# Eight places for expert results, all dispatch rounds ahead of the additions, and a join by loads and VectorE

### What is the reference?

```python
scores = jax.nn.softmax(x2d @ wg_router.T, axis=-1)
topk_w, topk_idx = jax.lax.top_k(scores, TOP_K)                 # TOP_K = 6, E = 32
C = CAP_FACTOR * (T * TOP_K // E)                               # 384
...
xe = jnp.zeros((E, C, D), x2d.dtype).at[flat_idx, safe_pos].add(x_rep)
g = jnp.einsum('ecd,edf->ecf', xe, w_gate)
u = jnp.einsum('ecd,edf->ecf', xe, w_up)
ye = jnp.einsum('ecf,efd->ecd', jax.nn.silu(g) * u, w_down)
y_tok = ye[flat_idx, safe_pos] * vmask
y = jnp.sum(y_tok.reshape(T, TOP_K, D) * topk_w[..., None], axis=1)
sh = jax.nn.silu(x2d @ ws_gate) * (x2d @ ws_up) @ ws_down
return y + sh                                                   # added to x
```

### What does the change do?

The ring of results `y` grows from 3 to 8. A new tile `owner` holds the rows' indices in a ring of 16, copied out of the loaded rows by VectorE; the additions read it, and a place in the ring of loaded rows is free once ScalarE has weighed the expert. All six rounds of the dispatch go ahead of the first addition. The join at the end is done by loads of both arrays to the SBUF, four VectorE additions and four stores.

```diff
--- before.py
+++ after.py
@@ -1636,7 +1636,7 @@
 
 
 
-    WRING, XRING, YRING = 4, 6, 3
+    WRING, XRING, YRING, KEPT = 4, 6, 8, 16
     SENT = 8 - TOP1
     EARLY = TOP1 - 1
     CW = D + 1
@@ -1650,6 +1650,7 @@
         e_h, e_l = sb("e_h", [P, WRING, W1E], F32R), sb("e_l", [P, WRING, W1E], F32R)
         x_raw = sb("x_raw", [P, XRING, SLOTS, ROW1])
         slot_of = sb("slot_of", [P, TT, 8], I32)
+        owner = sb("owner", [P, KEPT, SLOTS, 1], I32)
 
         norm = Norm(nc, net, "n3", mem, full=True, xc=row[:, :, 0:D])
         norm.full = only_early("xn", [P, DC, T])[:, :, :]
@@ -1718,6 +1719,13 @@
         def adds(n):
             return combined[n % 2], 16 * SLOTS * (n // 2 + 1)
 
+        def by_tile(ap):
+            return ap.rearrange("(i p) d -> p i d", p=P)
+
+        def sums(j):
+
+            return x_loaded[j], 16 * (len(range(j, EXP1, XRING)) + 2)
+
         def turned_bank():
             return ps[:, 0:DC, 0:CAPACITY]
 
@@ -1745,7 +1753,7 @@
                     if n < TOP1:
                         sp.wait_ge(dispatched[n], 16 * TT)
                     if n >= XRING:
-                        sp.wait_ge(*adds(n - XRING))
+                        sp.wait_ge(y_weighed, n - XRING + 1)
                     sp.dma_start(x_raw[:, n % XRING, :, :], slots_of(n)).then_inc(x_loaded[n % XRING], 16)
 
                 load_slots(0)
@@ -1760,9 +1768,14 @@
                     if n + RAW - 1 < EXP1:
                         load_weights(n + RAW - 1)
                 sp.wait_ge(x_stored, 16 * (TT // 2))
-                for n in (EXP1 - 2, EXP1 - 1):
-                    sp.wait_ge(*adds(n))
-                sp.wait_ge(merged, 16)
+                for parity, (to, src) in enumerate(((net.x[:, :, :], out), (row[:, :, 0:D], net.second))):
+                    sp.wait_ge(*adds(EXP1 - 2 + parity))
+                    for j in range(TT // 2):
+                        sp.dma_start(to[:, 2 * j:2 * j + 2, :], by_tile(src)[:, 2 * j:2 * j + 2, :]).then_inc(x_loaded[j], 16)
+                for j in range(TT // 2):
+                    sp.wait_ge(merged, j + 1)
+                    sp.dma_start(by_tile(out)[:, 2 * j:2 * j + 2, :], net.x[:, 2 * j:2 * j + 2, :]).then_inc(x_stored, 16)
+                sp.wait_ge(x_stored, 16 * TT)
 
             @block.tensor
             def _(pe):
@@ -1956,7 +1969,7 @@
                     elif n == 0:
                         pool.wait_ge(x_stored, 16 * (TT // 2))
                     for b in range(SLOTS):
-                        which = x_raw[:, n % XRING, b, D:D + 1].bitcast(I32)
+                        which = owner[:, n % KEPT, b, :]
                         nc.gpsimd.indirect_dma_start(out=net.second if n % 2 else out, out_offset=bass.IndirectOffsetOnAxis(ap=which, axis=0),
                                                      in_=y[:, n % YRING, b, :], in_offset=None, bounds_check=T - 1,
                                                      oob_is_err=False, compute_op=ALU.add).then_inc(combined[n % 2], 16)
@@ -1964,16 +1977,10 @@
                 pool.wait_ge(consts, 69)
                 pool.wait_ge(routed, 2)
                 pool.wait_ge(net.slots_empty, 16 * (EXP1 // 8) + 16)
-                for k in range(2):
+                for k in range(TOP1):
                     dispatch(k)
-                for n in range(EXP1 + 2):
-                    if n + 2 < TOP1:
-                        dispatch(n + 2)
-                    if n >= 2:
-                        combine(n - 2)
-                for n in (EXP1 - 2, EXP1 - 1):
-                    pool.wait_ge(*adds(n))
-                nc.gpsimd.dma_start(out, net.second, accum_op=ALU.add, max_dma_last_dim=4096).then_inc(merged, 16)
+                for n in range(EXP1):
+                    combine(n)
 
             @block.vector
             def _(dve):
@@ -2047,6 +2054,9 @@
 
                 def low_slots(n):
                     dve.wait_ge(x_high, n + 1)
+                    if n >= KEPT:
+                        dve.wait_ge(*adds(n - KEPT))
+                    nc.vector.tensor_copy(owner[:, n % KEPT, :, :], x_raw[:, n % XRING, :, D:CW].bitcast(I32))
                     nc.vector.tensor_tensor(x_l[:, n % 2, :, :], turned_bank(), x_h[:, n % 2, :, :].bitcast(F32),
                                             ALU.subtract).then_inc(x_split, 1)
 
@@ -2076,6 +2086,10 @@
                         nc.vector.tensor_tensor(act[:, s, 0, :], ps[:, 3, 0:CAPACITY], silu[:, s, 0, :], ALU.mult).then_inc(timed, 1)
                     if n < EARLY:
                         low_slots(n + 1)
+                for j in range(TT // 2):
+                    dve.wait_ge(*sums(j))
+                    pair = net.x[:, 2 * j:2 * j + 2, :]
+                    nc.vector.tensor_tensor(pair, pair, row[:, 2 * j:2 * j + 2, 0:D], ALU.add).then_inc(merged, 1)
 
 
 def program(nc, dram, out, upto=99):
```

### Where does the old version spend its time?

One profiled execution on the slowest core, in us unless ns is written; L12 is line 12 of the kernel. 1 busy time (PEld: TensorE's weight loads), 2 busy tenths in 40 slices (PEclk: granted clock), 3 DMA queues, 4 the chain that ended last, 5 costly groups with the idle time before them and its releaser, 6 DMA issues. The chain is left out here.

```text
span 1171.1 us, 18000 instructions
## 1 busy us (share of the span) xinstructions
PE 1050.8 (90%) x6224; PEld 893.7 (76%) x6224; DVE 738.4 (63%) x1247; ACT 608.8 (52%) x1026; POOL 627.4 (54%) x407
## 2 busy tenths in 40 slices
PE   5899999999999999999995899978869777999990
PEld 5788888888888888888884765645658767999990
DVE  4877755777657776576755744565885444777760
ACT  3666643666436665466633434425324245888770
POOL 1665533646227562366412267742324777888884
PEclk9999999999999999999997999988997888999996
DMA  4000000000001694000002246621200667878863
GB/s 169 1 27 1 19 1 3 28 1 18 1 3 48 194 208 92 1 1 1 1 1 74 95 136 220 216 75 32 73 5 31 208 200 208 207 202 218 216 117 46
DMA packets 46792, 99.57 MB, mean 85 GB/s; under 512 B 13073, under 2 KB 29014, under 8 KB 45040
## 3 DMA queue, kind: packets, MB, share of 16 engines
q1 hardware_dynamic: 30304, 84.02, 23.4%
q0 software_dynamic: 16400, 14.39, 6.7%
HBM read 83.88 MB, written 37.17 MB: 103 GB/s over the span
## 5 line engine op out<-in xcount | busy, mean ns | idle before, releaser
L411 POOL TENSOR_TENSOR at_prob<-at_prob,at_inv_sum 128x1024 f32<-128x1024 f32 x128 | 243.8, 1907 | 285.2 <-DVE at_inv_sum L635 285.2
L600 ACT ACTIVATE at_pt_h<-ps 128x512 fp32r<-128x512 f32 x256 | 139.2, 596 | 148.5 <-PE ps L526 148.5
L685 DVE TENSOR_TENSOR at_pt_l<-ps,at_pt_h 128x512 fp32r<-128x512 f32 x256 | 164.6, 685 | 60.7 <-ACT at_pt_h L600 60.5
L674 DVE TENSOR_REDUCE at_neg_max<-ps 128x1 f32<-128x1024 f32 x128 | 156.1, 1220 | 39.6 <-PE ps L40 39.2
L567 ACT ACTIVATE at_prob<-ps,at_neg_max 128x1024 f32<-128x1024 f32 x128 | 143.7, 1123 | 18.1 <-DVE at_neg_max L674 18.1
L526 PE MATMUL ps<-ident,at_prob 128*128 128x128 f32 x1024 | 133.8, 274 | 3.8 <-POOL at_prob L411 3.8
L526 PEld LDWEIGHTS ps<-ident,at_prob 128*128 128x128 f32 x1024 | 120.0, 141 | 21.0 <-POOL at_prob L411 4.7
L38 PE MATMUL ps<-at_k_h,at_q_h 128*128 128x512 f32 x256 | 108.9, 425 | 0.0
L40 PE MATMUL ps<-at_k_h,at_q_l 128*128 128x512 f32 x256 | 100.7, 393 | 0.0
L38 PE MATMUL ps<-at_pt_h,at_v_h 128*128 128x512 f32 x256 | 100.5, 392 | 0.0
L39 PE MATMUL ps<-at_k_l,at_q_h 128*128 128x512 f32 x256 | 100.4, 392 | 0.0
(11 more groups left out here) (290 smaller groups left out, 2566.7 us busy)
## 6 DMA issues: line engine op xcount, KB each, us to landing
e_raw<-in_we SPq DMA_DIRECT2D x32, 624.0 KB, 5.5
f_cw_row<-cw SPq DMA_DIRECT2D x32, 512.0 KB, 4.9
slots<-in_empty SPq DMA_DIRECT2D x4, 3468.0 KB, 61.2
f_x_raw<-slots SPq DMA_DIRECT2D x32, 433.5 KB, 4.2
f_e_raw<-in_we SPq DMA_DIRECT2D x32, 128.0 KB, 2.8
at_wq_raw<-in_wq SPq DMA_DIRECT2D x4, 512.0 KB, 3.3
at_wo_raw<-in_wo SPq DMA_DIRECT2D x4, 512.0 KB, 3.3
x<-in_x SPq DMA_DIRECT2D x2, 512.0 KB, 4.4
```

Source lines behind the costliest of these rows:

```text
L411: nc.gpsimd.tensor_tensor(prob[:, t % RING, :], prob[:, t % RING, :], inv_sum[:, t:t + 1].broadcast_to([P, T]), ALU.mult).then_inc(normed, 1)
L600: nc.scalar.activation(pt_h[:, e[1] % PT, :], turned(e[1]), ACT.Copy).then_inc(pt_high, 1)
L674: nc.vector.tensor_reduce(neg_max[:, t:t + 1], slot(n, start), AX.XY, ALU.max, negate=True).then_inc(maxed, 1)
L685: nc.vector.tensor_tensor(pt_l[:, e[1] % PT, :], turned(e[1]), pt_h[:, e[1] % PT, :].bitcast(F32), ALU.subtract).then_inc(pt_split, 1)
```

### How long did it take before?

| | before |
|---|---|
| median of 3 runs (range) | 1175.19 us (1174.88 to 1180.13) |
| profiled execution: its time, its span | 1173.23 us, 1171.1 us |
| the stage of the change begins | about 874 us |
| 900 to 950 us: TensorE busy, GpSimd busy, granted clock | 37.13 us, 38.48 us, 0.90 |
| 950 to 1000 us | 39.41 us, 40.31 us, 0.83 |
| 1000 to 1050 us | 49.57 us, 41.94 us, 1.00 |
| 1050 to 1100 us | 49.74 us, 42.54 us, 1.00 |
| 1140 to 1150 us (10 us) | 3.01 us, 8.35 us, 0.91 |
| VectorE busy, 1000 to 1050 us | 35.98 us |
| addition to `out`, to `second`: count, mean | 48 at 1.698 us, 48 at 1.677 us |
| dispatch: count, mean | 48 at 1.058 us |

### What was predicted before the run?

GpSimd's sequence of indirect DMAs (48 dispatches, 96 additions) was taken to bound the kernel, with TensorE second. From 1175.2 us: minus 2 (waits), plus 1 (tail), minus 0.5 (slow additions), about 1173.5 us; range 1166.5 to 1180.5.

### Did it help?

Faster: a run takes 0.65% less time than it did.

| | before | after |
|---|---|---|
| median (range, runs) | 1177.03 us (1174.88 to 1180.78, 10) | 1170.31 us (1163.77 to 1173.39, 10) |
| ratio, 95% interval | | 0.9935 [0.9915, 0.9954] |
| profiled execution: its time, its span | 1173.23 us, 1171.1 us | 1170.14 us, 1168.3 us |
| first dispatch starts | 897.07 us | 899.35 us |
| first dispatch to the end of the last addition | 258.4 us | 256.9 us |

The change makes the kernel 6.7 us faster, 0.65%. The profiled execution of before was a lucky one: 3.8 us under its median and faster than each of the ten runs, while that of after lies at its median. So the two spans differ by 2.8 us only, and the 2.3 us that after has lost when the dispatch starts come from stages that the change doesn't touch.

The account below looks back on a forecast made before the run.

Parts of the forecast that it names:

- some 4.5 us to the end of the span: At the kernel's end before the change: the time from the old join's landing to the end of the span.
- the tail lose about 1 us: After the last addition: the new join's ending costs about 1 us of the 2 us gained on GpSimd.
- The term for the new join: After the last addition: 1 MB load about 7 us, last VectorE sum 0.7 us, last store about 3 us: 10.7 us.
- The 7 us for 1 MB of the second array: In the new join: loading 1 MB of the second array takes about 7 us, estimated from 4.4 us for 512 KB.
- 9 to 10 us of the join with its issue: At the end before the change: the old join's time including its issue, compared with 10.7 us for the new one.
- The order is neutral on GpSimd: On GpSimd: putting dispatch round 5 first delays the first addition by 10.7 us and frees the same 10.7 us behind it.
- some 2 us: On GpSimd: gain from its few real waits, such as 1.55 us for ScalarE's result before 986.83 us.
- 0.5 us of fewer slow additions: On GpSimd: 0.5 us gained by fewer slow additions, once VectorE's weight splitting ends earlier.
- TensorE end near 1134 us: On TensorE: with eight places for results it may run some 6 to 10 us ahead, but this shortens no addition.
- VectorE's copy of the indices is off the path: On VectorE: the copy of the indices is tiny and off the path of GpSimd's indirect DMAs.
- The feared stretching of landings into steady waits: At the additions: landings stretch past 6 us per pair; 0.2 us more per expert gives about 1181 us; slower had chance 0.12.
- The case given the best chance, within 0.5%: Whole kernel: time within 0.5% of before, chance 0.66, against 0.22 for faster and 0.12 for slower.

### Why was the prediction right in its range and wrong in its sum?

**The main cause: 3.9 of the 6.7 us are the end of the program after a DMA of GpSimd's queue.** The kernel before joined its two arrays by one accumulating DMA that GpSimd issued as the last act. In three profiles of kernels with that join its last traffic was followed by 5.1 to 5.5 us of nothing, of which SyncE waited 4.3 us at the end of the stage's block (in a fourth, where a further load ran meanwhile, 2.2 us). In five profiles of kernels whose last transfers are SyncE's stores that wait is 0.2 us, and the silence 0.8 to 0.9 us. Three comparisons carry it:

- With the new join alone put into the kernel before, it took 1172.78 us against 1176.67 us, and the time from the end of the last addition to the end of the span was 11.6 us, where two profiles of before have 15.3 and 15.7 us (five profiles with the new join have 10.9 to 13.2 us). With the rest of the change but the old join it took 1173.93 us.
- With the changed kernel's four last stores issued from GpSimd's queue, it took 1176.22 us against 1169.41 us, and the wait at the block's end was 4.8 us, with no DMA that adds.
- With one more load behind the old join, SyncE issued that load 0.1 us after the join's landing, and the span still ended 4.6 us after that landing, as in the three profiles without the load (4.5 us each). So the landing is known at once, and what takes the time is the closing of the block once GpSimd's queue has been the last to work. What happens in that closing no run shows. In the changed kernel that queue's last landing, at about 1159.2 us, lies 9 us ahead of the end, and the closing is hidden.

In the Trainium skill, "DMA: Bandwidth & Descriptors", section "SWDGE vs HWDGE vs iDMA", accumulation during a DMA is tied to GpSimd's software path. No run here tried it from another queue; if so, the old join could not have been moved, and giving up the addition in the DMA is the price of ending on SyncE's queue. The same page of the Trainium skill, section "Anatomy of one DMA — SWDGE (gpsimd) path", names a fixed cost of about 2 us per DMA for setup and completion; the 4.3 us here come behind a landing that SyncE had already seen, and are not in it.

**The step that failed: "some 4.5 us to the end of the span" were carried over to the new tail.** The forecast took the 4.5 us behind the join's landing as a fixed end of every execution and so had the tail lose about 1 us. From the last landing that SyncE waits for to the end of the span it was 4.3 us before and 0.2 us after. The term for the new join was too large as well: 10.7 us for the loads of the second array, the last sum and the last store measured 8.9 us to the last landing (1159.24 to about 1168.1 us). The 7 us for 1 MB of the second array, an estimate from a 512 KB load, were 5.0 us until the last sums could start at 1164.22 us; the last sums took 1.4 us for 0.7 us. Nor do the "9 to 10 us of the join with its issue" that it was set against follow from the rows: the 8.8 us there run from the issue, so the two terms as written lose 1.9 us and not 1. In return a cost was missed: SyncE sees the last addition's landing 3.0 us after GpSimd's instruction ends, against 1.6 us before. The load of `out` runs beside it in the changed kernel and may be what delays it; no run tried it without that load.

**The order is neutral on GpSimd: right as a count of instructions, but not as a result.** The 144 indirect DMAs stayed and in the first profile of each kernel took the same busy time, 212.8 us before and 212.6 us after (50.8 + 81.5 + 80.5 and 52.4 + 80.0 + 80.2). The four profiles with both the rings and the new order have 254.5, 256.8, 256.9 and 258.6 us from the first dispatch to the end of the last addition (mean 256.7); the six with one of them or neither have 258.4 to 262.0 us (mean 260.2). That is 3.5 us, though the two groups touch and the 254.5 us come from an execution 8 us under its kernel's median; the first profile of before showed only 1.5 us of it, since it was an execution with few waits. The forecast had 2.5 us here: "some 2 us" of real waits and 0.5 us of fewer slow additions. Both mechanisms were right and both sizes a little small: in the means of the two groups the waits at the additions beyond the steps of 0.30 us are 3.6 and 1.3 us, and the additions' busy time 161.3 and 160.0 us. In median times, the rings, the copy and the order brought 2.7 us with the old join kept (interval 0.7 to 3.9 us).

**Neither half does it alone.** On top of the new join, which alone gives a ratio of 0.9968, the rings alone gave 0.9970, the new order alone 0.9978, both 0.9935 and 0.9934. Each of these ratios is uncertain by some 0.002, so it is clear that each lacks something without the other (on one chip the kernel without the rings took 1175.32 us and the change 1169.41 us), but not that either alone brings exactly nothing. TensorE's last matmul says the same: it ends 239.5 to 242.2 us after the first dispatch in the four profiles with both, and 246.7 to 251.0 us in the six others. (The forecast had TensorE end near 1134 us, 10 us sooner; in the two profiles of the changed kernel it ended 5 and 7 us sooner by that measure than in the first profile of before.) TensorE and GpSimd go at the same pace, about 5.95 us per expert (additions of successive experts in the changed kernel start at 1014.48, 1020.45 and 1026.40 us), so it is likely that neither catches up after a wait. With the order alone the three places for results tie ScalarE to the landings (5.9 us of waits); with the rings alone GpSimd still waited 3.3 us for landings, the steps of 0.30 us included. That a lead of finished results is what the two make together is read from single traces, and no run isolates it; nor was it tried whether eight places or the separate indices matter more.

**VectorE's copy of the indices is off the path: right.** It takes 0.17 us per expert, and with copy and rings added to the new join the time from the first dispatch to the end of the last addition was 259.8 us, against 259.6 us without them. The feared stretching of landings into steady waits, which would have made the kernel slower, did not come: the changed kernel's two profiles have 0.7 and 3.0 us of waits at the additions beyond the steps of 0.30 us, those of the kernel before 2.0 and 3.6 us.

In sum: the tail was put at 1 us lost where 3.9 us were gained (4.9 us off), the waits with the slow additions at 2.5 us gained where the kernel with the old join gained 2.7 us. The forecast gain was 1.7 us (its terms add up to 1.5 us) and the measured one 6.7 us. That the forecast of 1173.5 us was still only 3.2 us too high is luck in its start, the median of three runs of before, 1175.2 us, where ten runs gave 1177.03 us; and the range of 7 us to each side was wide enough for the missed term. The case given the best chance, within 0.5%, did not come: the ratio says 0.65% faster, with an interval from 0.46 to 0.85%.

### What carries over to other kernels?

Look at what stands between the last DMA traffic and the end of the span before calling it fixed: if the last transfer is of GpSimd's queue, a kernel like this one has some 4 us to gain by letting SyncE's queue finish, even with more bytes moved. Where two engines have the same pace, as here, a deeper ring may pay only together with an order that lets one of them get ahead first. A gain of half a per cent needs several executions: the spans of the first two profiles differ by 2.8 us, the medians by 6.7 us.

### What did the runs show that was not expected?

- The end of this block waits 4.3 to 4.8 us after a last DMA of GpSimd's queue and 0.2 us after a last DMA of SyncE's. The wait runs from the landing, and other work can hide it: behind a further load of 2.0 us only 2.2 us of it were left.
- The landing itself is seen at once: a load that waited for the old join was issued at 1174.17 us, 7.9 us after the join's issue, where the profile has the landing at 7.8 us. The last traffic lies 0.7 us earlier.
- One join by a DMA with addition of 1 MB and one by 2 MB of loads, four sums and 1 MB of stores move data for nearly the same time behind the last addition, 10.2 and 11.1 us in the first profiles of the two kernels, since half of the loads are issued ahead of the end of the last additions (1152.83 us) and the first stores are issued (1162.58 us) before the last loads have landed. In single windows of 1 us the DMA engines moved up to 349 GB/s in the new join and 205 to 225 GB/s in the old one.
